# A graph network's 10,000 nodes in three classes: source slots become node tiles, 20 tiles run their first half early

**Profile.** One profiled execution on the slowest core, in us unless ns is written; L12 is line 12 of the kernel. 1 busy time (PEld: TensorE's weight loads), 2 busy tenths in 40 slices (PEclk: granted clock), 3 DMA queues, 4 the chain that ended last, 5 costly groups with the idle time before them and its releaser, 6 DMA issues. The chain is left out here.

```text
span 1385.4 us, 17174 instructions
## 1 busy us (share of the span) xinstructions
PE 1138.5 (82%) x5127; PEld 874.2 (63%) x5127; DVE 839.7 (61%) x1995; ACT 585.6 (42%) x973; POOL 847.5 (61%) x835
## 2 busy tenths in 40 slices
PE   3488988947588899983899958895999799999996
PEld 1366766735467678861677736673666688777774
DVE  2555555528677876621677724443677587767675
ACT  2334555613034444420445414432344465555563
POOL 7066666429377355646766556774665487777752
PEclk8699999977579999995899979997999899999998
DMA  8133333232123633345554412223444224444431
GB/s 211 51 80 89 87 90 88 73 93 87 38 74 78 87 87 99 83 120 157 165 149 138 135 41 70 74 78 90 148 143 129 64 86 129 137 137 134 136 100 57
DMA packets 89097, 142.46 MB, mean 103 GB/s; under 512 B 41571, under 2 KB 41861, under 8 KB 88755
## 3 DMA queue, kind: packets, MB, share of 16 engines
q0 software_dynamic: 54384, 88.49, 24.1%
q1 hardware_dynamic: 33257, 50.37, 12.1%
q10 hardware_dynamic: 1364, 2.50, 0.7%
HBM read 101.24 MB, written 61.82 MB: 118 GB/s over the span
## 5 line engine op out<-in xcount | busy, mean ns | idle before, releaser
L1594 POOL DMA_INDIRECT out<-n_s,node_of x79 | 80.6, 1020 | 141.9 <-ACT n_s L1654 106.7
L186 PE MATMUL n_mm<-w_dense_hi,n_hi 128*128 128x512 f32 (+1 forms) x316 | 139.0, 440 | 10.7 <-PEq L156 8.3
L186 PE MATMUL n_mm<-w_slot_hi,n_hi 128*128 128x512 f32 (+1 forms) x316 | 131.1, 415 | 6.0 <-DVE n_s L1730 6.0
L186 PE MATMUL n_mm<-w_dense_lo,n_hi 128*128 128x512 f32 (+1 forms) x316 | 126.7, 401 | 0.0
L186 PE MATMUL n_mm<-w_dense_hi,n_lo 128*128 128x512 f32 (+1 forms) x316 | 126.3, 400 | 0.0
L186 PE MATMUL n_mm<-w_slot_hi,n_lo 128*128 128x512 f32 (+1 forms) x316 | 124.9, 395 | 0.0
L186 PE MATMUL n_mm<-w_slot_lo,n_hi 128*128 128x512 f32 (+1 forms) x316 | 124.7, 395 | 0.0
L1578 POOL TENSOR_TENSOR n_xs<-n_xs,half_c 128x512 f32<-128x512 f32 (+1 forms) x79 | 102.7, 1299 | 1.9
L328 ACT ACTIVATE waste<-key_row,key_col 125x2500 bf16<-125x2500 f32 x40 | 94.7, 2368 | 5.7 <-PEq L156 5.7
L1560 POOL DMA_INDIRECT n_xs<-in_x,node_of x79 | 79.6, 1008 | 25.4 <-issue 25.4
L1546 POOL DMA_INDIRECT node_fields<-table,node_of x79 | 79.5, 1006 | 23.8 <-issue 23.2
(11 more groups left out here) (315 smaller groups left out, 3348.1 us busy)
## 6 DMA issues: line engine op xcount, KB each, us to landing
neigh<-c_res SPq DMA_DIRECT2D x60, 224.0 KB
vrow<-by_src SPq DMA_DIRECT2D x20, 224.0 KB
xrow<-x_by_src SPq DMA_DIRECT2D x20, 224.0 KB
x_new<-u SPq DMA_DIRECT2D x20, 224.0 KB
z_rows<-z SPq DMA_DIRECT2D x20, 224.0 KB
z_rows<-h_z SPq DMA_DIRECT2D x20, 224.0 KB
m_all<-in_L_gnn_W SPq DMA_DIRECT2D x3, 1024.0 KB, 10.9
later_w<-in_L_gnn_W POOLq DMA_DIRECT2D x4, 512.0 KB, 4.5
```

Source lines behind the costliest of these rows:

```text
L186: last = nc.tensor.matmul(bank[0:m, :], a[:, k, 0:m], b[:, k, :], start=(n == 0), stop=(n == 3 * KC - 1))
L1594: self.pool.indirect_dma_start(out, bass.IndirectOffsetOnAxis(ap=node_of[0:m, c:c + 1], axis=0), s2[c % NS][0:m, :], None, bounds_check=se ...
```

**Starting point.**

| what | before |
|---|---|
| time, median of 3 runs | 1384.79 us |
| profiled execution, its time and its span | 1387.09 us, 1385.4 us |
| TensorE busy, share of the span | 1138.5 us, 82% |
| VectorE busy | 839.7 us, 61% |
| GpSimd busy | 847.5 us, 61% |
| ScalarE busy | 585.6 us, 42% |
| mean granted TensorE clock | 0.911 |

**Reference program.**

```python
N, E, D, H = 10000, 2500, 512, 8          # x (N, D); src and dst (E,), dst sorted
def _ln(x, axis=-1): ...                  # layer norm, no gain
# layer 0: attention along the edges
xn = layernorm(x) * ln_g + ln_b
q, k, v = xn @ Wq + bq, xn @ Wk + bk, xn @ Wv + bv
ws = einsum(q[src], k[dst], per head) * SCALE * edge_attr_8
att = softmax of ws over the edges of one src
values = segment_sum(att * v[dst], src, N)
x1 = _ln(x + (x + (values @ W1 + b1) @ W2 + b2))
# layer 1: two graph convolutions
h = relu(node_vec * (x1 @ W0_1) + segment_sum(ew * (x1 @ W1_1)[src], dst) + gb1)
h = relu(node_vec * (h @ W0_2) + segment_sum(ew * (h @ W1_2)[src], dst) + gb2)
return _ln(x1 + (h + x1) * 0.5)
```

**Patch.** A source slot is one of the 2,500 places of the edges sorted by source; the slot that ends a run of one source holds that source's values. After the change the slots that end no run are filled with other nodes, whose attention part is multiplied by 0. So the 20 tiles of slots are node tiles, with x1 and dense1 from the attention stage, and 7,500 nodes are left, in 59 tiles: 0 to 38 without an edge, done in full as before, and 39 to 58, whose norm and dense1 run beside the sums, with both results stored. The last stage loads x1 for the 40 remaining tiles and does only the neighbour sum, dense2 and the last norm, with four PSUM banks for each of its two uses. The ordering of the nodes moves from the attention stage to the q/k/v stage; v has one PSUM bank there in place of two.

```diff
@@ sizes @@
+    REST = N - E
+    MID = -(-REST // P)
...
-        FIRST, AFTER1, AFTERH, END = -7, 18, 26, NC + 4
-        DOUBLE = FREE + 1
+        FIRST, AFTER1, AFTERH, END = -7, 16, 28, MID + 1
...
@@ q/k/v stage, vector engine (the ordering, moved here) @@
+                    step(a)
+                    for j in count_chunks(a.c):
+                        count_ones(j)
+                    if a.c == 5:
+                        classes()
+                    if a.c == 6:
+                        positions()
+                    for j in order_chunks(a.c):
+                        order_ones(j)
+                    if a.c == 18:
+                        list_nodes()
@@ q/k/v stage, GpSimd (x_by_src and node_vec gathers go) @@
-                    at(send_x, a.later(1))
@@ q/k/v stage @@
-                qkv = [[ps1(f"p_{n}{b}") for b in range(2)] for n in "qkv"]
+                qkv = [[ps1(f"p_{n}{b}") for b in range(d)] for n, d in zip("qkv", (2, 2, 1))]
@@ softmax stage, GpSimd: the nodes that fill the idle slots @@
+                pool.wait_ge(s_pick, 4)
...
+                for t in range(ET):
+                    alone(pool)
+                    pool.indirect_dma_start(filler[:, t:t + 1], None, others, bass.IndirectOffsetOnAxis(ap=rank_i2[:, t:t + 1], axis=0),
+                                            bounds_check=bound, oob_is_err=False).then_inc(s_fill, 16)
@@ attention stage, GpSimd @@
+                    at(fetch_x, a.later(2))
+                    if 0 <= a.c < 5:
+                        for t in range(4 * a.c, 4 * a.c + 4):
+                            fetch_fields(t)
+                    if 0 <= a.c < 4:
+                        for t in range(5 * a.c, 5 * a.c + 5):
+                            send_field(t)
+                    if a.c == 5:
+                        pool.wait_ge(a_brow, 16 * ET)
+                        prepare_dst()
...
@@ node pipeline: tiles from 39 on run their first half only @@
             def step(self, k):
-                node(self.fetch_free_fields, k + 7)
+                node(self.fetch_fields, k + 7)
                 node(self.fetch_x, k + 7)
-                node(self.fetch_new, k + 5)
                 node(self.add, k + 4)
-                if k >= FREE:
-                    node(self.fetch_nb, k + 1)
-                node(self.send, k - 3)
+                node(self.send, k - 3, FREE)
...
             node(dense1, k)
             node(turn1, k + 2)
-            node(turn2, k - 1)
-            node(dense2, k - 2)
+            node(turn2, k - 1, FREE)
+            node(dense2, k - 2, FREE)
...
-        sum_by_dst(False, AFTERH, FREE)
+        sum_by_dst(False, AFTERH, END)
@@ last stage, GpSimd and tensor engine @@
-                nodes.fetch_nb(FREE)
-                for k in range(FREE, END):
-                    nodes.step(k)
+                for k in range(-4, LAST + 4):
+                    last(fetch_nb, k + 4)
+                    last(add, k + 1)
+                    last(send, k - 3)
...
-                for k in range(FREE, END):
-                    nodes_tensor(pe, k)
+                for k in range(0, LAST + 1):
+                    last(turn, k)
+                    last(dense, k - 1)
```

More of the change, by code:

```diff
@@ L51 @@
 WS = D
-SRC, DST, EW, RANKB, DIAG = WS + H, WS + H + 1, WS + H + 2, WS + H + 3, WS + H + 4
-ROW = DIAG + 4
+SRC, DST, EW, RANKB = WS + H, WS + H + 1, WS + H + 2, WS + H + 3
+ROW = RANKB + 1
 FIELDS = ROW - WS
-TSRC, TDST, TDIAG, THIRD = range(4)
+TDST, TDIAG, THIRD = range(3)
 class Tile:
@@ L241, in build, with cols, count_chunks, order_chunks @@
             p_rank = [sem("p_rank_src"), sem("p_rank_dst")]
+            CE, CN = 5, 4
+            NCH = -(-NC // CN)
+            ends_i = sb("ends_i", [T, 2 * ET], I32)
+            part_i = sb("part_i", [P, NC], I32)
+            end_lane, end_col = sb("end_lane", [T, 2 * ET], BF16), sb("end_col", [T, 2 * ET], BF16)
+            node_i, lane_i = sb("node_i", [P, NC], I32), sb("lane_i", [P, P], I32)
+            lane, lane_col = sb("lane", [P, P], BF16), sb("lane_col", [P, 1])
+            valid, alone_f, used_f = sb("valid", [P, NC]), sb("alone_f", [P, NC]), sb("used_f", [P, NC])
+            run_alone, run_used = sb("run_alone", [P, NC]), sb("run_used", [P, NC])
+            totals, shifts = sb("totals", [P, 2]), sb("shifts", [P, 3])
+            pos_lane, pos_col = sb("pos_lane", [P, NC], BF16), sb("pos_col", [P, NC], BF16)
+            c_made, c_lane, c_end, c_one, c_count = (sem(f"c_{n}") for n in ("made", "lane", "end", "one", "count"))
+            c_f, c_run, c_tot, c_shift, c_off, c_pos = (sem(f"c_{n}") for n in ("f", "run", "tot", "shift", "off", "pos"))
+            c_eq, c_held, c_lanes, c_inv, c_node = (sem(f"c_{n}") for n in ("eq", "held", "lanes", "inv", "node"))
+            def cols(j):
+                return min(CN, NC - CN * j)
+            def count_chunks(c):
+                return range(2 * c, 2 * c + 2) if 0 <= c < 4 else ()
+            def order_chunks(c):
+                return range(2 * (c - 7), min(2 * (c - 7) + 2, NCH)) if c >= 7 else ()
             project_sems = list(part_sems)
@@ L345, in step @@
                     at(high, a.later(1))
+                    for j in order_chunks(a.c - 1):
+                        lanes(j)
                     at(rank_dst, a.later(1))
@@ new lines, in count_ones @@
+                def count_ones(j):
+                    b = j % 2
+                    if j >= 2:
+                        dve.wait_ge(c_count, j - 1)
+                    for out_, key in ((one_row, end_lane), (one_col, end_col)):
+                        last = nc.vector.tensor_tensor(out_[b][0:T, :, :],
+                                                       lane[0:T, :].rearrange("p (o c) -> p o c", o=1).to_broadcast([T, CE, P]),
+                                                       key[:, CE * j:CE * (j + 1)].rearrange("p (t o) -> p t o", o=1).to_broadcast([T, CE, P]),
+                                                       ALU.is_equal)
+                    last.then_inc(c_one, 1)
@@ L486, in project, with count, shift_rows, order_nodes @@
                     pe.wait_ge(p_lo, a.t + 1)
-                    if not a.early(2):
-                        pe.wait_ge(free, a.t - 1)
-                    product(qkv[n][b], hi[side][b], lo[side][b], w).then_inc(p_mm[n], 1)
+                    deep = len(qkv[n])
+                    if not a.early(deep):
+                        pe.wait_ge(free, a.t - deep + 1)
+                    product(qkv[n][a.buf(deep)], hi[side][b], lo[side][b], w).then_inc(p_mm[n], 1)
+                def count(j):
+                    pe.wait_ge(c_one, j + 1)
+                    for i in range(CE):
+                        last = nc.tensor.matmul(count_ps[j // 4], one_row[j % 2][0:T, i, :], one_col[j % 2][0:T, i, 0:NC],
+                                                start=(j % 4 == 0 and i == 0), stop=(j % 4 == 3 and i == CE - 1))
+                    last.then_inc(c_count, 1)
+                def shift_rows():
+                    pe.wait_ge(c_tot, 2)
+                    nc.tensor.matmul(shift_ps[:, 0:2], before[:, :], totals[:, :], start=True, stop=True).then_inc(c_shift, 1)
+                    nc.tensor.matmul(shift_ps[:, 2:3], ones[:, :], totals[:, 0:1], start=True, stop=True).then_inc(c_shift, 1)
+                def order_nodes(j):
+                    pe.wait_ge(c_held, j + 1)
+                    pe.wait_ge(c_lanes, j + 1)
+                    for i in range(cols(j)):
+                        last = nc.tensor.matmul(node_ps, one_row[j % 2][:, i, :], held[j % 2][:, i, :, :].rearrange("p v c -> p (v c)"),
+                                                start=(j == 0 and i == 0), stop=(CN * j + i == NC - 1))
+                    last.then_inc(c_inv, 1)
                 def step(a):
@@ L494, in step @@
                     at(turn, a.later(1))
+                    for j in count_chunks(a.c - 1):
+                        count(j)
+                    if a.c == 6:
+                        shift_rows()
+                    for j in order_chunks(a.c - 1):
+                        order_nodes(j)
                     if a.exists():
@@ L671, in build @@
         near = whole.enter_context(nc.sbuf_tensor("src_fields", [T, ET, FIELDS], F32))
-        place_i = whole.enter_context(nc.sbuf_tensor("place_i", [T, 4, ET], I32))
-        PLACE, SLOT, RB, SRCI = range(4)
+        rank_dst = whole.enter_context(nc.sbuf_tensor("rank_dst", [T, ET], I32))
+        end_f = whole.enter_context(nc.sbuf_tensor("end_f", [T, ET], F32))
+        filler = whole.enter_context(nc.sbuf_tensor("filler", [T, ET], I32))
+        s_fill = nc.alloc_semaphore("s_fill")
         rec_den = whole.enter_context(nc.sbuf_tensor("rec_den", [T, ET, H], F32))
@@ L693, in build @@
             ends = sb("ends", [T, ET])
-            stage = [m_all[:, KC * i:KC * (i + 1), :] for i in range(3)]
+            stage = [m_all[:, KC * i:KC * (i + 1), :] for i in range(2)] + [sb("stage_b2", [P, KC, D])]
```

(172 more changed lines are left out.)

697 lines of the change are left out of this document (306 added, 391 removed).

**Forecast.** TensorE was taken to bound the last stage before the change, GpSimd's work after it; -110 (last stage) +80 (sums) -15 (attention) +10 (q/k/v) +5 (softmax) = -30 us, so 1355 us, range 1315 to 1398.

**Outcome.** Change in run time: +9.4%.

The changed kernel takes 1515.12 us (median of 4 runs, 1512.29 to 1517.85) against 1384.97 us, a ratio of 1.094 with a 95% interval of 1.0914 to 1.0966: 130 us slower. The profiled execution took 1512.29 us with a span of 1510.5 us.

The account below looks back on a forecast made before the run.

Parts of the forecast that it names:

- the last stage would fall to 185 us: Last stage: 4 to 4.4 us a tile plus 15 us start and drain, about 185 us, 110 less than 295.
- the ordering would cost q/k/v 10 us: q/k/v stage: the ordering lengthens it by 10 us, as VectorE, busy 129.6 of 242 us, stands ahead of TensorE.
- the softmax stage would pay 5 us for 20 gathers: Softmax stage: the twenty added filler gathers add some 5 us.
- the sums would pay 80 us for 20 more first halves: Sums, TensorE at 84%: twenty more first halves cost 3.4 to 4.3 us each, +80 us.
- the attention stage would give back 15 us: Attention stage: the ordering of the nodes leaves it, -15 us.
- The way to the other side that was named: Last stage 5.5 us a tile, sums' first halves 5 us each, kernel near 1410 us; slower by over 0.3%: chance 0.16.

**Why the prediction was wrong.**

Forecast were 1355 us, with a range of 1315 to 1398; measured were 1515.12.

**The main cause.** The change takes work away, but two new program orders tie the engines in a circle, and a store stands in front of a load. In the last stage ScalarE fills the neighbour buffer of the tile four ahead (with the default row, over which GpSimd then gathers) behind the relu of the present tile; GpSimd's gather waits for that fill and stands in front of the add that the next relu needs. Each tile then costs the whole circle of 6.03 us. With the fill moved in front of the relu, and nothing else, the kernel took 1443.87 in place of 1515.12 us, with 4.26 us a tile. In the q/k/v stage the matmuls that put the nodes in order wait for a scaling that stands on ScalarE behind work that waits for VectorE, and VectorE waits for the product behind those matmuls; with the scalings moved to the front of ScalarE's step, and nothing else, the kernel took 1467.18 us. With both, and the node list stored behind the loads of the softmax stage, it took 1378.24 us, 0.993 of the kernel before.

Point by point:

- **That the last stage would fall to 185 us, as GpSimd would need 4 to 4.4 us a tile: wrong as a forecast of the change, and the largest miss, 88 of the 155 us between the -30 us that were forecast and the +125.5 us of the spans.** This is the step that failed: the forecast added up what each engine has to do, took the busiest for the pace, and had no term for the order in which ScalarE and GpSimd take up work of different tiles. The busy time was nearly right (GpSimd 141.7 us for 40 tiles, 3.5 us a tile against 3.3), but no engine set the pace: the stage took 272.5 us with all of them idle for 40% of the time or more. With the circle cut it took 202.3 us, and the 4.26 us a tile then measured lies in the forecast's 4 to 4.4 us; the rest of the difference to 185 us is start and drain (202.3 less 40 times 4.26 is 32 us, where 15 were allowed).
- **That the ordering would cost q/k/v 10 us: wrong by 33.5 us.** The stage grew by 43.5 us. It was seen that VectorE stands ahead of TensorE; it was not seen that ordering matmuls in front of product k, with their operand on ScalarE behind a root that waits for VectorE, make a second circle. TensorE waited 49.7 us for that operand, and 2.7 us with the scalings first; the stage then took 236.3 us, some 5 us less than before the change, although the ordering is in it.
- **That the softmax stage would pay 5 us for 20 gathers: wrong by some 31 us.** It grew by 36.5 us. The forecast had no term for the store of the node list in front of the loads: with the store moved behind them the stage took 83.2 in place of 97 us, so 13.8 us are that store. The gathers were sized too small, by the trace at some 20 us: they run on GpSimd one by one, 1.57 us from one to the next, until 438.6 us, while VectorE is done at 421.3 us and idle for 21.5 us before the next stage, against 1.1 us before the change. With all three orders put right VectorE is still idle there, for 20.2 us. A run without the gathers, or with them elsewhere, was not made, so whether these 20 us can be won is open.
- **That the sums would pay 80 us for 20 more first halves (norm and dense1 of a node tile): right.** They grew by 85 us, 4.3 us for each half, at the upper end of the 3.4 to 4.3 us of the forecast; they kept that in all four further kernels (545 to 546 us, from the first instruction of the sums). No run took the halves out of the sums again, so that the halves are the 85 us is read from the trace's busy time alone: TensorE's grew by 79.9 us there, from 377.7 to 457.6.
- **That the attention stage would give back 15 us: right.** It gave 15.5 us.
- **The way to the other side that was named** (GpSimd, VectorE and the loads all near their limits, 5.5 us a tile) had the sign right and the cause wrong, so that its 5.5 us a tile came near the measured 6.03 us by luck: with six output buffers in place of three the kernel took 1516.22 us, no change, and DMA moved 125 GB/s in the last stage where it could move 169 as soon as the fill stood first. Its sum was off as well: 40 tiles of 5.5 us with the 15 us of start and drain, and 20 halves at 5 us, make 1425 us with the other terms of the forecast, not 1410.

The program order decides here: the fill needs nothing from the relu, and yet ScalarE waited in front of the relu and did not start the fill. The Trainium skill says in "PSUM — Partial Sum Buffer", section "Engine vs sequencer instructions": "ScalarE/VectorE/GpSimdE queues are strict FIFO." The trace agrees: in the turn from 1324.53 to 1330.97 us, ScalarE was idle for 3.92 us in front of the relu, with a fill of 1.05 us behind it.

So the change was worth something: with its orders put right it is 7.5 us faster than the kernel before in the same comparison (1378.24 and 1385.7 us), and not 30. The 94 us that the last stage then gives (295 less 200.6) go for the most part to the 87 us that the sums pay for the added halves (545.7 less 459), and the 15 us of the attention stage and the 5 of q/k/v to the 23 us that the softmax stage still pays (85.8 less 63, to the first instruction of the next stage).

**What to carry to other kernels.**

Before a stage is priced by its busiest engine, walk the circle: from one instruction of a tile along the waits and, on each engine, along what stands in front in program order, until the same instruction of the next tile; in the last stage here the circle set the pace at 6.03 us a tile, and with it cut the pace came to 4.26 us, against 3.56 us of work of the busiest engine. Work for tiles ahead (fills, prefetches, scalings) belongs in front of the work that waits for the present tile; both moves that showed it here were on ScalarE. When all engines of a stage are idle for 40% and the waits name each other in turn, look for such a circle first: here a move of one line won 71 us.

**What the runs showed of the hardware.**

- TensorE's waits in the q/k/v stage cost more than their length, as the clock is lower behind them. In the q/k/v stage of the changed kernel, with 49.7 us of waits for the scaling, the granted clock was 0.87 and TensorE was busy for 216.8 us; with the scalings first it was 0.98 and 199.7 us for the same 995 instructions. Behind a wait of 5.07 us matmuls of 512 columns took 0.63 us and started 0.43 us apart, at a granted clock of 0.50 (227.5 to 230.6 us); from 231 us on it was 1.00, and they took 0.40 us and started 0.23 us apart: the lower and the higher of the two levels of the clock, 1.2 and 2.4 GHz.
- A store of 2,688 single numbers of 4 bytes in front of it in the same queue held up a small load: its first reader started 17.3 us after its issue began (344.37 to 361.64 us); with the store behind it, the load was issued at 294.80 us and its first reader started at 298.52 us, 3.7 us later. The issue of the load's two pieces took 9.66 us behind the store and 1.83 us in front of it.
